# Expert rows added to the residuals in DRAM by indirect DMA, in place of a gated sum at the end

## The chip, the cores and the metric

One core of a Trainium2 chip runs the kernel. The metric is the device time of one execution in microseconds. Three runs of the kernel before took 359.0, 355.85 and 358.68 us; the median is 358.68.

## What is computed

The input x is [8, 192, 16, 16]: 8 images of 256 tokens with C = 192 channels, 2048 tokens in all, float32. One block of a transformer is computed:

```
x = x + window_attention(layernorm_over_channels(x))      # 8x8 windows, 12 heads of 16, relative bias
t = tokens of x                                            # [2048, 192]
s = layernorm(t) @ gate_w + gate_b                         # 6 experts
(s1, e1), (s2, e2) = the two greatest of s
g1, g2 = softmax(s1, s2)
expert(e, v) = gelu(v @ w1[e] + b1[e]) @ w2[e] + b2[e]     # 192 -> 768 -> 192, erf gelu
out = t + g1 * expert(e1, layernorm(t)) + g2 * expert(e2, layernorm(t))
```

The result goes back to the layout [8, 192, 16, 16].

## The kernel before

**Engines and queues.** The program is written out by hand, one instruction stream for each engine: PE (matmul and transpose), DVE, ACT, POOL and SP. Each stream runs in its own order, and waits on semaphores are all that orders one against another. SP issues nearly all plain transfers, POOL the indirect ones. No planner moves anything: what stands behind a waiting instruction in a stream waits too.

**Attention.** The tokens are cut into NT = 16 tiles of 128. Work goes in slots (`slot_`, one in each engine's stream): in slot s the scores of tile s are made, tile s + 2 is brought in, tile s - 1 (`last`) is weighed and projected, and tile s - 2 (`old`) is normalized once more and routed. Slots 4 to 13 stand in a hardware loop, two to a round; the others are written out. In DVE's slot the order is: the greatest scores (`greatest`, L796), the new tile, the scores less the greatest, the old tile's normalized rows (`rows_of`, L809), the weighted values (`weighed`, L823 and L827), the new tile's normalization, the logits, the place numbers (`places_of`, L834), the choice of experts (`choose`, L842 to L853), the residual (`residual`, L859), the slot numbers of the old tile's rows (`places_found`, L865 to L872) and the moments (`moments`, L878 and L883). The residual stays in SBUF, in `ytok`, to the end. SP's slot loads an input tile and pieces of the experts' weights.

**Routing.** Each token gives two rows of ROW = 194 numbers: 192 normalized values, a number that says where the expert's result is to go (2 x token + k, as an integer), and one unused. POOL scatters them by indirect DMA into the DRAM tensor `routed`, sorted by expert (L486). ACT copies the second row from the first (`second_row`, L601). The difference of the two greatest logits is collected in `gtmp`. After the last tile, ACT makes one exponential of all 16 tiles' differences (L664), and DVE makes both gates from it in three operations (L988 to L992), between the block table (L964 to L985) and the first expert block. Rows that only pad a block carry the number SKIP, which is out of bounds, so the transfer leaves them out.

**Experts.** NBLK = 37 blocks of 128 rows of one expert each. SP loads a block's rows (L418), PE turns them, DVE splits them in parts (`x_parts`), PE multiplies up, ACT makes the gelu, PE turns and multiplies down (`down`), ACT takes the low part of the result out of PSUM (`ylow_`), POOL adds b2 (`add_b2`, L525), DVE adds the other part (`y_out`, L1023), and POOL scatters the 128 rows by indirect DMA into the DRAM tensor `made` [4096, 192] (`store_rows`, L530). There are two buffers of y rows; DVE's `y_out` waits for the scatter of two blocks before.

**End.** When all scatters have landed, SP loads `made` back in 8 transfers, one an image (L434). For each tile DVE makes residual + g1 * row + g2 * row (`gated`, L1055), PE turns the result (L1368), ACT copies it out of PSUM (L703), and SP stores it (L437).

Of the kernel before, what the change touches and what calls it, by code (L numbers as in the profile page):

```python
# [6 lines left out]
B, C, IMG = 8, 192, 16  # L7
# [15 lines left out]
SKIP = 1 << 20  # L23
# [31 lines left out]
def constants():  # L55
# [16 lines left out]
    place = 2 * (p[:, None, None] + P * np.arange(NT)[None, :, None]) + np.arange(2)[None, None, :]  # L72
    places = np.concatenate([place.reshape(P, 2 * NT), np.full((P, 1), SKIP)], 1).astype(np.int32)
# [3 lines left out]
def program(nc, x, wqT, wkT, wvT, woT, wo_b, relT, coords, gate_w, gate_b, w1, b1, w2, b2,  # L77
# [7 lines left out]
    made = nc.dram_tensor("made", [2 * N, C], f32, kind="Internal").ap()  # L85

    with ExitStack() as ctx:
# [8 lines left out]
        places = sb("places", [P, 2 * NT + 1], i32)  # L96
# [74 lines left out]
        gates = sb("gates", [P, 2, NT])  # L171
        gtmp = sb("gtmp", [P, NT])
# [12 lines left out]
        ring = sb("ring", [P, NBLK], i32)  # L185
        dest = [sb(f"dest{n}", [P, 1], i32) for n in range(2)]

        free = [arena[:, n * 4 * P:(n + 1) * 4 * P] for n in range(4)] + [bias[:, :, :, :].bitcast(f32).rearrange("p t a b -> p (t a b)"), hid, raw1[0], raw1[1]]
        oc = [part[0:CH, 0:4 * P].rearrange("p (k n) -> p k n", k=2) for part in free]
        back = w2s[:, 0:NT, :].bitcast(f32)  # L190
        z = [prob[n % 2][:, n // 2 * 3:n // 2 * 3 + 3, :].rearrange("p a b -> p (a b)") for n in range(4)]
# [74 lines left out]
        p_tot, v_tab, v_gate, a_gate, s_pad = (sem(n) for n in ("p_tot", "v_tab", "v_gate", "a_gate", "s_pad"))  # L266
# [4 lines left out]
        v_lo, v_bxh, v_bx, v_ring, v_yrow = (sem(n) for n in ("v_lo", "v_bxh", "v_bx", "v_ring", "v_yrow"))  # L271
# [5 lines left out]
        v_z1, v_z, p_z, a_z = (sem(n) for n in ("v_z1", "v_z", "p_z", "a_z"))  # L277
# [40 lines left out]
        made_v = made.rearrange("(b t p k) c -> b p t (k c)", b=B, p=P, k=2)  # L318
# [4 lines left out]
        def _(sp):  # L323
# [109 lines left out]
            for b in range(B):  # L433
                sp.dma_start(back[:, 2 * b:2 * b + 2, :], made_v[b]).then_inc(s_back[b], 16)  # L434
            for b in range(B):
                sp.wait_ge(a_z, b + 1)
                sp.dma_start(out_v[b], oc[b]).then_inc(s_out, 16)  # L437
# [3 lines left out]
        def _(pool):  # L441
# [56 lines left out]
            pool.tensor_copy(padrow[:, C:C + 1].bitcast(i32), places[:, 2 * NT:2 * NT + 1]).then_inc(g_dst, 2)  # L498
# [18 lines left out]
            bound = pool.to_reg(2 * N - 1)  # L517

            pool.wait_ge(v_tab, TABLE)
            pool.wait_ge(s_b2, 16)  # L520

# [5 lines left out]
            def store_rows(b, par):  # L527
                add_b2(b, par)
# [8 lines left out]
            if NBLK % 2:  # L537
                store_rows(NBLK - 1, 0)
# [859 lines left out]
```

## Time and profile before

| what | value |
|---|---|
| runs | 359.0, 355.85, 358.68 us, median 358.68 |
| profiled execution | 355.0 us, of which the span from first to last instruction is 353.2 |
| granted clock of PE over the span | 0.942 |
| PE busy | 311.4 us, 88% |
| PE weight load busy | 284.8 us, 81% |
| DVE busy | 235.0 us, 67% |
| ACT busy | 170.6 us, 48% |
| POOL busy | 157.3 us, 45% |
| chain that ended last | PE 82%, DVE 7%, DMA 4%, issue 3% |
| the scatters into `made`, POOL L530 | 37, 994 ns each on POOL |
| bytes moved by DMA | 26.94 MB, 76 GB/s on average |

Attention lasts to about 156 us, the first expert block begins at 163, the last product of the experts ends at 330, and the end lasts from 335 to 353. Busy time is that of an engine's own instructions; issuing a transfer doesn't count, except for POOL's indirect ones, where POOL makes the descriptors. "Issue" in a column of waits is time in which the engine waited for nothing that the trace shows. A wait for several semaphores is put down to the one that came last.

### The profile page before, as it was taken

How to read it: one execution, taken by the hardware profiler on the slowest of the kernel's cores; microseconds unless marked ns; L12 is line 12 of the kernel's file. 1: busy time of each engine (PE TensorE's matmuls, PEld its weight loads, DVE VectorE, ACT ScalarE, POOL GpSimd, SP SyncE). 2: the span in 40 equal slices, each digit the busy share in tenths (PEclk: the TensorE clock that was granted, in tenths of full speed). 3: DMA queues.
4: the chain of work that ended last, by engine and by line, in shares of the span. 5: the costliest groups of instructions: out<-in, count | busy, mean ns of one | idle time of the engine just before them, and what ended most of it. 6: DMA issues, size and time to landing. Idle time of an engine off the chain costs nothing.

```text
span 353.2 us, 10645 instructions
## 1 busy us (share of the span) xinstructions
PE 311.4 (88%) x3048; PEld 284.8 (81%) x3049; DVE 235.0 (67%) x870; ACT 170.6 (48%) x391; POOL 157.3 (45%) x203
## 2 busy tenths in 40 slices
PE   4999999999999998603999999999999999999245
PEld 4788888888888887502899999999999999999222
DVE  7965688878878787763466666666666666665265
ACT  1354766767657676420444444444444444444123
POOL 0783347776676765570023333333333333334400
PEclk9999999999999999955999999999999999999855
DMA  5765112332222304011111111111111111110096
GB/s 125 203 180 159 58 60 83 89 105 89 67 89 67 107 28 137 23 56 46 24 30 46 45 44 45 45 45 47 35 45 45 34 45 45 45 35 22 24 328 206
DMA packets 25614, 26.94 MB, mean 76 GB/s; under 512 B 4241, under 2 KB 22898, under 8 KB 25594
## 3 DMA queue, kind: packets, MB, share of 16 engines
q1 hardware_dynamic: 21850, 20.20, 19.9%
q0 software_dynamic: 3312, 6.33, 5.2%
q8 instruction: 11, 0.18, 0.2%
q10 hardware_dynamic: 432, 0.15, 0.2%
q14 instruction: 9, 0.07, 0.1%
HBM read 18.05 MB, written 9.08 MB: 77 GB/s over the span
## 4 chain that ended last, share of the span: by engine, by line
PE 82%; DVE 7%; DMA 4%; issue 3%; POOL 1%; ACT 1%; SPq 1%; DVEq 0%; POOLq 0%; ACTq 0%
PE bank L1068 37%; PE up_ps L1068 25%; PE up_ps L1323 7%; DVE soft L1055 3%; PE up_ps L1145 3%; PE bank L1097 2%; PE up_ps L1137 2%; PE bank L1302 1%; PE bank L1137 1%; PE bank L1105 1%; PE bank L1303 1%; DMA w2s<-made 1%; PE bank L1191 1%; DMA gw<-in_gate_w 1%; DMA routed<-row,slot 1%
## 5 line engine op out<-in xcount | busy, mean ns | idle before, releaser
L530 POOL DMA_INDIRECT made<-row,dest x37 | 36.8, 994 | 97.8 <-DVE row L1023 97.8
L1068 PE MATMUL bank<-w2s,split 128*128 x444 | 72.0, 311 | 1.4 <-DVE split L1014 1.4
L1068 PEld LDWEIGHTS bank<-w2s,split 128*128 128x128 f32 x444 | 64.2, 189 | 1.7 <-issue 1.6
L1014 DVE TENSOR_TENSOR split<-up_ps,split 128x384 fp32r<-128x384 f32 x74 | 37.8, 553 | 41.7 <-ACT split L677 41.7
L670 ACT ACTIVATE soft<-up_ps 128x768 f32<-128x768 f32 x37 | 30.0, 812 | 44.7 <-PE up_ps L1068 44.7
L1068 PE MATMUL up_ps<-w1h,split 128*128 x148 | 41.8, 364 | 1.7 <-DVE split L1009 1.5
L677 ACT ACTIVATE split<-up_ps 128x384 fp32r<-128x384 f32 x74 | 32.3, 489 | 11.3 <-PE up_ps L1323 11.3
L486 POOL DMA_INDIRECT routed<-row,slot x32 | 32.8, 1025 | 9.4 <-issue 9.4
L684 ACT ACTIVATE soft<-bank 128x192 f32<-128x192 f32 x37 | 12.3, 332 | 43.7 <-PE bank L1068 23.1
L1323 PE MATMUL up_ps<-cst,soft 128*128 128x128 f32 x222 | 30.3, 272 | 0.6 <-ACT soft L670 0.6
L525 POOL TENSOR_TENSOR soft<-soft,b2all 128x192 f32<-128x192 f32 x37 | 22.6, 611 | 17.5 <-ACT soft L684 16.7
L1068 PEld LDWEIGHTS up_ps<-w1h,split 128*128 128x128 f32 x148 | 25.2, 194 | 2.3 <-issue 2.3
L1003 DVE CAST split<-bank 128x128 fp32r<-128x128 f32 x37 | 10.8, 292 | 24.1 <-PE bank L1303 24.1
L1323 PEld LDWEIGHTS up_ps<-cst,soft 128*128 128x128 f32 x222 | 24.6, 140 | 0.9 <-ACT soft L670 0.9
L1068 PE MATMUL up_ps<-w1e,split 66*128 x74 | 25.3, 342 | 0.0
L1068 PE MATMUL up_ps<-w1l,split 128*128 x74 | 25.3, 341 | 0.0
L1068 PE MATMUL up_ps<-w1m,split 128*128 x74 | 25.2, 340 | 0.0
L446 POOL TENSOR_SCALAR veps<-mv 128x1 f32<-128x1 f32 x32 | 7.6, 238 | 39.2 <-DVE mv L883 30.1
L448 POOL TENSOR_TENSOR rstd<-veps,half_neg 128x1 f32<-128x1 f32 x32 | 18.3, 572 | 2.7
L1368 PE MATMUL bank<-cst,soft 128*96 128x128 f32 x32 | 8.7, 428 | 10.9 <-DVE soft L1055 10.9
L1068 PE MATMUL bank<-xnT,wq 96*96 96x128 f32 x128 | 17.9, 284 | 0.0
L1068 PE MATMUL bank<-xnT,wk 96*96 96x128 f32 x128 | 17.9, 283 | 0.0
(183 smaller groups left out, 710.4 us busy)
## 6 DMA issues: line engine op xcount, KB each, us to landing
row<-routed SPq DMA_DIRECT2D x37, 97.0 KB, 1.9
raw<-in_w SPq DMA_DIRECT2D x12, 288.0 KB, 4.2
w2s<-made SPq DMA_DIRECT2D x8, 384.0 KB, 6.1
raw<-in_w SPq DMA_DIRECT2D x12, 192.0 KB, 3.4
raw<-in_w SPq DMA_DIRECT2D x6, 384.0 KB, 2.9
xin<-in_x SPq DMA_DIRECT2D x8, 96.0 KB, 2.0
arena<-in_x SPq DMA_DIRECT2D x8, 96.0 KB, 2.0
out<-arena SPq DMA_DIRECT2D x4, 192.0 KB, 3.6
```

Source lines behind the costliest of these rows:

```text
L448: pool.tensor_tensor(rstd_[:, :], veps_[:, :], half_neg[:, :], ALU.pow).then_inc(g_r, 1)
L486: pool.indirect_dma_start(out=routed[:, :], out_offset=bass.IndirectOffsetOnAxis(ap=slot[t.par][:, k:k + 1], axis=0), in_=row[t.par][k][:, ...
L525: pool.tensor_tensor(ylow[par][:, :], ylow[par][:, :], b2all[:, bass.ds(e * C, C)], ALU.add).then_inc(g_b2, 1)
L530: pool.indirect_dma_start(out=made[:, :], out_offset=bass.IndirectOffsetOnAxis(ap=dest[par][:, :], axis=0), in_=yrow[par][:, 0:C], in_offs ...
L670: act.activation(hid.rearrange("p (n c) -> p n c", n=2), up_ps[:, 0:2, 0:HW_F], ACT.Gelu).then_inc(a_gelu, 1)
L677: act.activation(hTh[:, 3 * n:3 * n + 3, :], up_ps[:, 2 + n, 0:3 * P].rearrange("p (a b) -> p a b", a=3), ACT.Copy).then_inc(a_hi, 1)
L684: act.activation(ylow[par][:, :], bank_y(par)[:, C:2 * C], ACT.Copy).then_inc(a_ylow, 1)
L1003: dve.tensor_copy(xh, first)
L1014: dve.tensor_tensor(hTl[:, 3 * n:3 * n + 3, :], up_ps[:, 2 + n, 0:3 * P].rearrange("p (a b) -> p a b", a=3), hTh[:, 3 * n:3 * n + 3, :].bi ...
L1055: dve.scalar_tensor_tensor(out=sum_, in0=back[:, t, k * C:(k + 1) * C].rearrange("p (k c) -> p k c", k=2), scalar=gates[:, k, t:t + 1], in ...
L1068: return pe.matmul(o, a, b_, start=start, stop=stop)
L1323: ins = pe.transpose(up_ps[:, 2 + f // 3, (f % 3) * P:(f % 3 + 1) * P], hid[:, f * P:(f + 1) * P], ident)
```

## The change

Each row now carries the token's number and its gate, both as float32. The gates are made tile by tile, in the attention slots: ACT makes the exponential of one tile's difference (`gate_exp`), and DVE's `places_found` makes 1 + e, the reciprocal (first gate) and the product (second gate) straight into the rows. `places_of` copies one number, not two, and stands ahead of the row write in `rows_of`; ACT's copy of the second row takes one column more. The collected gates and their four operations behind the last tile are gone.

SP stores the residual of each tile to the DRAM tensor `acc` [2048 + 128, 192] (`keep_residual`, 16 stores, each behind a wait for the tile's residual and ahead of that slot's weight loads). POOL waits once for all of them.

In the experts' stage DVE's `y_out` multiplies the sum by the gate (a second operation over 192 columns, behind a wait for the first, and one more copy of a column). POOL's indirect DMA adds the rows to `acc` in place of writing them to `made` (`compute_op=ALU.add`). Two blocks can hold rows of the same token, so POOL now waits for the landing of the block before, ahead of each add. Padding rows carry the numbers 2048 to 2175 and are added to the 128 spare rows of `acc`.

At the end SP loads `acc` (half the bytes of `made`), PE turns what was loaded, ACT and DVE copy every other image out of PSUM, with four banks in place of two, and SP stores.

```diff
+            def keep_residual(t):
+                if not t.there():
+                    return
+                sp.wait_ge(v_y, t.n + 1)
+                sp.dma_start(res_v[bass.ds(t.n, 1), :, :, :].rearrange("a p k c -> (a p) k c"),
+                             halves(token(t.n))).then_inc(s_res, 16)
             def slot_(i, r):
                 load_x(Tile(i, r + 4))
+                keep_residual(Tile(i, r - 1))
...
-                sp.dma_start(back[:, 2 * b:2 * b + 2, :], made_v[b]).then_inc(s_back[b], 16)
+                sp.dma_start(back[:, 2 * b:2 * b + 2, :], acc_v[b]).then_inc(s_back[b], 16)
...
-            def store_rows(b, par):
+            def store_rows(b, par, before):
                 add_b2(b, par)
+                if not isinstance(b, int) or b >= 1:
+                    pool.wait_ge(s_made[1 - par], before)
                 wait_apart(pool, v_yrow, b + 1)
                 pool.indirect_dma_start(
-                    out=made[:, :], out_offset=bass.IndirectOffsetOnAxis(ap=dest[par][:, :], axis=0),
-                    in_=yrow[par][:, 0:C], in_offset=None, bounds_check=bound, oob_is_err=False).then_inc(s_made[par], 16)
+                    out=acc[:, :], out_offset=bass.IndirectOffsetOnAxis(ap=dest[par][:, :], axis=0),
+                    in_=yrow[par][:, 0:C], in_offset=None, compute_op=ALU.add).then_inc(s_made[par], 16)
...
+            def gate_exp(t):
+                act.wait_ge(v_gap, t.n + 1)
+                act.activation(gexp[t.par][:, :], gap[t.par][:, :], ACT.Exp).then_inc(a_gexp, 1)
...
                 if new.there():
                     xn_flip(new)
+                if old.there():
+                    gate_exp(old)
...
                 dve.wait_ge(g_rs2, t.n + 1)
                 if t.after(2):
                     dve.wait_ge(s_scat[t.par], 32 * t.pair)
+                places_of(t)
...
-                for k in range(2):
-                    dve.tensor_copy(row[t.par][k][:, C:C + 1].bitcast(i32), places[:, bass.ds(2 * t.n + k, 1)])
+                dve.tensor_copy(row[t.par][0][:, C:C + 1], places[:, bass.ds(t.n, 1)])
...
             def places_found(t):
+                first, second = (row[t.par][k][:, C + 1:ROW] for k in range(2))
+                dve.wait_ge(a_gexp, t.n + 1)
+                dve.tensor_scalar(gsum[t.par][:, :], gexp[t.par][:, :], 1.0, None, ALU.add).then_inc(v_gsum, 1)
                 dve.wait_ge(p_pos, t.n + 1)
...
+                dve.wait_ge(v_gsum, t.n + 1)
+                dve.reciprocal(first, gsum[t.par][:, :]).then_inc(v_gone, 1)
                 dve.tensor_tensor(seen[:, :], seen[:, :], cnt[t.par][:, :], ALU.add).then_inc(v_seen, 1)
+                dve.wait_ge(v_gone, t.n + 1)
+                dve.tensor_tensor(second, gexp[t.par][:, :], first, ALU.mult)
...
-                dve.tensor_copy(dest[par][:, :], ring[:, bass.ds(b, 1)])
-                dve.tensor_tensor(yrow[par][:, 0:C], bank_y(par)[:, 0:C], ylow[par][:, :], ALU.add).then_inc(v_yrow, 1)
+                kept = ring[:, bass.ds(b, 1), :].rearrange("p a n -> p (a n)")
+                dve.tensor_copy(gate[par][:, :], kept[:, 1:2])
+                dve.tensor_tensor(yrow[par][:, 0:C], bank_y(par)[:, 0:C], ylow[par][:, :], ALU.add).then_inc(v_ysum, 1)
+                dve.tensor_copy(dest[par][:, :], kept[:, 0:1])
+                dve.wait_ge(v_ysum, b + 1)
+                dve.tensor_scalar(yrow[par][:, 0:C], yrow[par][:, 0:C], gate[par][:, :], None, ALU.mult).then_inc(v_yrow, 1)
...
-            dve.wait_ge(v_gate, 3)
-            for t in range(0, NT, 2):
-                for k in range(2):
-                    gated(t, k)
-                    gated(t + 1, k)
+            for b in range(1, B, 2):
+                dve.wait_ge(p_z, 2 * b + 2)
+                dve.tensor_copy(oc[b], bank[b % 4][0:CH, :].rearrange("p (k n) -> p k n", k=2)).then_inc(v_z, 1)
```

## Rows read from the trace of the kernel before

**Rows 1.** Busy time by stretch; (x) counts instructions, PEclk is the granted clock share.
```profile
60.00:140.00 80.00, 78.04 (x1145) 67.80 (x1144) 64.29 (x256) 54.69 (x149) 55.07 (x73) 1.00 0.28 87
...
165.00:339.00 174.00, 162.65 (x1108) 160.26 (x1108) 100.48 (x368) 74.64 (x148) 59.40 (x74) 0.97 0.15 44
339.00:353.20 14.20, 8.71 (x32) 4.55 (x32) 10.19 (x31) 4.74 (x8) 0.00 (x0) 0.50 0.81 269
```

**Rows 2.** Order of time, DVE, one attention slot; start, length, line, [idle before <-releaser].
```profile
109.55 0.37 DVE L859 TENSOR_TENSOR ytok<-bank,ytok 128x200 f32 x1 [0.26 <-PE bank L1068]
...
110.18 0.36 DVE L878 BATCH_NORM_STATS2 st<-ytok 128x6 f32 x1
...
113.59 0.37 DVE L809 TENSOR_SCALAR row<-ytok,mv,rstd 128x192 f32 x1
114.04 0.23 DVE L823 RECIPROCAL inv<-bank 128x12 f32<-128x12 f32 x1
114.30 0.36 DVE L827 TENSOR_TENSOR osb<-bank,inv 128x192 f32<-128x192 f32 x1
...
115.70 0.17 DVE L842 MAX8 top<-lg 128x8 f32<-128x8 f32 x1 [0.15 <-issue]
...
116.49 0.17 DVE L853 TENSOR_TENSOR cnt<-pick 128x6 bf16<-128x6 f32 x1
```

**Rows 3.** Order of time, PE, the same slot.
```profile
113.09 0.89 PE L1068 MATMUL bank<-vbd,soft 128*64 128x34 f32 x24
...
114.84 0.38 PE L1191 MATMUL bank<-cst,osb 128*96 128x128 f32 x2
...
115.75 0.94 PE L1068 MATMUL bank<-wo,oT 96*128 96x200 f32 x4
116.75 0.17 PE L1068 MATMUL up_ps<-cnt,earlier 128*128 128x6 bf16 x1
```

**Rows 4.** Chain of work that ended last, the end; start, length, what.
```profile
332.81 2.11 DMA made<-row,dest
...
334.94 3.52 DMA w2s<-made
...
350.04 0.59 ACT raw L703
```

**Rows 5.** DMA issues; count, KB each, median us from issue to landing.
```profile
row<-routed SPq DMA_DIRECT2D x37, 97.0 KB, 1.9
...
b2all<-in_b SPq DMA_DIRECT2D x1, 576.0 KB, 4.3
...
out<-raw SPq DMA_DIRECT2D x2, 192.0 KB, 2.1
```

**Rows 6.** Costliest groups on the page, PE at the end.
```profile
L1368 PE MATMUL bank<-cst,soft 128*96 128x128 f32 x32 | 8.7, 428 | 10.9 <-DVE soft L1055 10.9
```

**Rows 7.** Order of time, DVE, one experts' block.
```profile
244.14 0.35 DVE L1023 TENSOR_TENSOR row<-bank,soft 128x192 f32<-128x192 f32 x1
245.64 1.02 DVE L1014 TENSOR_TENSOR split<-up_ps,split 128x384 fp32r<-128x384 f32 x2 [1.15 <-ACT split L677]
```

**Rows 8.** Order of time, POOL, the same block.
```profile
245.29 0.99 POOL L530 DMA_INDIRECT made<-row,dest  x1 [2.60 <-DVE row L1023]
```

**Rows 9.** Order of time, DVE, the last blocks' rows.
```profile
322.08 0.35 DVE L1023 TENSOR_TENSOR row<-bank,soft 128x192 f32<-128x192 f32 x1
...
331.66 0.35 DVE L1023 TENSOR_TENSOR row<-bank,soft 128x192 f32<-128x192 f32 x1
```

**Rows 10.** Order of time, ACT, the gates' exponential.
```profile
155.04 0.22 ACT L664 ACTIVATE gates<-gtmp 128x16 f32<-128x16 f32 x1 [0.60 <-DVE gtmp L845]
```

**Rows 11.** Order of time, SP's queue, the table's load.
```profile
136.66 0.28 SPq L408 DMA_DIRECT2D arena<-in_table_d  x1
```

**Rows 12.** Order of time, DVE, the end of attention.
```profile
150.98 0.36 DVE L859 TENSOR_TENSOR ytok<-up_ps,ytok 128x200 f32<-128x200 f32 x1
...
156.27 0.15 DVE L964 TENSOR_TENSOR upto_f<-bank,cst 1x6 f32<-1x6 f32 x1 [0.22 <-PE bank L1068]
```

More of the change, by code:

```diff
@@ L71, in constants @@
                             np.arange(NBLK) * P]).astype(np.float32)[None, :]
-    place = 2 * (p[:, None, None] + P * np.arange(NT)[None, :, None]) + np.arange(2)[None, None, :]
-    places = np.concatenate([place.reshape(P, 2 * NT), np.full((P, 1), SKIP)], 1).astype(np.int32)
+    places = (p[:, None] + P * np.arange(NT + 1)[None, :]).astype(np.float32)
     return c, table, places
@@ L170, in program @@
         slot = [sb(f"slot{n}", [P, 2], i32) for n in range(2)]
-        gates = sb("gates", [P, 2, NT])
-        gtmp = sb("gtmp", [P, NT])
+        gap, gexp, gsum = ([sb(f"{name}{n}", [P, 1]) for n in range(2)] for name in ("gap", "gexp", "gsum"))
         tot_i, nb_i = (sb(n, [1, E], i32) for n in ("tot_i", "nb_i"))
@@ L184, in program @@
         ylow = [prob[n][:, 6:9, :].rearrange("p a b -> p (a b)") for n in range(2)]
-        ring = sb("ring", [P, NBLK], i32)
+        ring = sb("ring", [P, NBLK, 2])
         dest = [sb(f"dest{n}", [P, 1], i32) for n in range(2)]
+        gate = [sb(f"gate{n}", [P, 1]) for n in range(2)]
         free = [arena[:, n * 4 * P:(n + 1) * 4 * P] for n in range(4)] + [bias[:, :, :, :].bitcast(f32).rearrange("p t a b -> p (t a b)"), hid, raw1[0], raw1[1]]
         oc = [part[0:CH, 0:4 * P].rearrange("p (k n) -> p k n", k=2) for part in free]
-        back = w2s[:, 0:NT, :].bitcast(f32)
-        z = [prob[n % 2][:, n // 2 * 3:n // 2 * 3 + 3, :].rearrange("p a b -> p (a b)") for n in range(4)]
+        back = w2s[:, 0:NT // 2, :].bitcast(f32).rearrange("p a (h c) -> p (a h) c", h=2)
         bank = [ctx.enter_context(nc.psum_tensor(f"bank{n}", [P, 512], f32)) for n in range(4)]
@@ L276, in program @@
         s_table = sem("s_table")
-        v_z1, v_z, p_z, a_z = (sem(n) for n in ("v_z1", "v_z", "p_z", "a_z"))
+        p_z, a_z, v_z = (sem(n) for n in ("p_z", "a_z", "v_z"))
         s_out = sem("s_out")
@@ L515, in _ @@
                 slot_(s // 2, s % 2)
[L517 removed]
             pool.wait_ge(v_tab, TABLE)
             pool.wait_ge(s_b2, 16)
+            pool.wait_ge(s_res, 16 * NT)
             def add_b2(b, par):
@@ L620, in slot_ @@
                     xn_flip(new)
+                if old.there():
+                    gate_exp(old)
                 if soon.there():
@@ L661, in _ @@
                 slot_(s // 2, s % 2)
-            act.wait_ge(v_gap, NT)
-            act.activation(gates[:, 1, :], gtmp[:, :], ACT.Exp).then_inc(a_gate, 1)
             def gelu(b):
@@ L699, in _ @@
                 blk(b, b % 2)
-            for b in range(B):
+            for b in range(0, B, 2):
                 act.wait_ge(p_z, 2 * b + 2)
-                act.activation(oc[b], bank[2 + b % 2][0:CH, :].rearrange("p (k n) -> p k n", k=2),
-                               ACT.Copy).then_inc(a_z, 1)
+                act.activation(oc[b], bank[b % 4][0:CH, :].rearrange("p (k n) -> p k n", k=2), ACT.Copy).then_inc(a_z, 1)
         @block.vector
@@ L890, in slot_ @@
                     logits_of(old)
-                    places_of(old)
                     choose(old)
@@ L910, in slot_ @@
                     logits_of(old)
-                    places_of(old)
                     choose(old)
@@ L985, in _ @@
             then(dve.tensor_scalar(off_i[:, :], off_f[:, :], float(PADROW), None, ALU.min))
-            dve.wait_ge(a_gate, 1)
-            dve.tensor_scalar(gtmp[:, :], gates[:, 1, :], 1.0, None, ALU.add).then_inc(v_gate, 1)
-            dve.wait_ge(v_gate, 1)
-            dve.reciprocal(gates[:, 0, :], gtmp[:, :]).then_inc(v_gate, 1)
-            dve.wait_ge(v_gate, 2)
-            dve.tensor_tensor(gates[:, 1, :], gates[:, 1, :], gates[:, 0, :], ALU.mult).then_inc(v_gate, 1)
             dve.memset(xe[REST:REST + 2, :].bitcast(f32), 1.0)
```

57 lines of the change are left out of this document (25 added, 32 removed).

## The prediction

> **What bounds the kernel now.** I read the busy time by stretch first, to see which engine sets each stage [rows 1]. From 60 to 140 us (attention) PE is busy 78.0 of 80 us and DVE 64.3; from 165 to 339 (experts) PE 162.7 of 174, DVE 100.5, POOL 59.4; in the last 14.2 us PE stands at the lower of its two clocks (0.50) and DVE is the busiest engine. PE sets the first two stages and has room in neither, so what the change adds on DVE and POOL there is free only while it stays inside their idle time. The end is another matter: nothing covers it, and it is where the change takes work away.
>
> The attention stage is tighter than those sums say. One slot of DVE [rows 2] beside the same slot of PE [rows 3] shows a ring: DVE adds the residual (109.55), runs on to the reciprocal (114.04) and the weighted rows (114.30, ended 114.66); PE turns those at 114.84, makes the output projection at 115.75, and DVE's next residual waits for that. The reciprocal started 0.06 after PE's product ended (113.09 + 0.89 = 113.98) and 0.08 after DVE's own preceding write ended (113.59 + 0.37 = 113.96). PE took the rows 0.18 after they were ready, of which some 0.06 is the handing over. So the ring has about 0.2 us of slack a slot, though DVE idles for 20% of the stage.
>
> **The end.** Now: the last scatter of expert rows is issued at 332.81 and has landed 2.11 later; the first load back lands 3.52 after its issue at 334.94; DVE gates and sums, PE turns, ACT's last copy runs at 350.04 for 0.59 [rows 4], and the span ends at 353.2, 2.57 behind it. The change removes all 32 DVE operations here and halves each load to 192 KB. First load: between 2.1 us (what a 192 KB store takes [rows 5]) and 3.52 (a 384 KB load); I take 2.5, nearer the transfer of equal size. PE: the 32 transposes are busy 8.7 us in groups of four, 1.09 a group, one lasting 0.43 [rows 6]; starts in a group are therefore (1.09 - 0.43) / 3 = 0.22 apart, and a group behind another costs 0.88. Eight groups, 7.0 us. The loads keep ahead (before, 384 KB was never later than DVE's 1.3 us a pair), and the copies out of PSUM, 0.59 each and now shared by ACT and DVE, keep up too. So 334.94 + 2.5 + 7.0 + 0.6 + 2.6 = 347.6: **5.5 us less**. Bounds: 3.52 for the first load and the mean 269 GB/s of this stretch [rows 1] for the 3.1 MB in and out leave 4 us; the first load at 2.1 and PE back at full clock for the last groups give 6.5.
>
> **What comes before it: the adds in a row.** Each add must now have landed before the next is issued. In the steady stretch DVE's row of a block ends at 244.14 + 0.35 = 244.49 and POOL's transfer is issued at 245.29, 0.80 later [rows 7, 8]. A block lasts 4.35 us (the stretch from 165 to the last product at 329 holds 37 of them, less the first one's start), so nothing waits while an add takes L below 4.35 - 0.80 = 3.55 from issue to landed. L isn't in this trace. Below: 2.11, the plain write of the same rows. Above: a read of 97 KB and then the write in series, 1.9 + 2.11 = 4.0 [rows 4, 5]. I can name nothing that makes an add faster than the write. A transfer overlaps the fixed parts of its read and its write, so I take the middle, 3.0. The experts' loop then hides it.
>
> In one sentence from the page: the Trainium skill, DMA: Bandwidth & Descriptors, "Latency and other measured facts", puts an HBM access at 0.2 us on average and 2 us at high load, which as an estimate would make L 2.3 or 4.1. No run here shows it yet; my sum doesn't use it.
>
> The last blocks come faster than the steady ones, as PE has no next block to fill them with: DVE's rows end at 322.43 and, three blocks on, 332.01 [rows 9]. The gate puts a small copy (0.1) ahead of DVE's sum and a 192-wide multiply behind it, priced as the like L809, 0.37 [rows 2]: 0.45 in all. In the loop that lies in DVE's 1.15 us of idle time before L1014 [rows 7]. At the end it is bare. Block 33's add is issued at 322.43 + 0.45 + 0.80 = 323.68, and each next one at least L + 0.80 later, so the last is issued at the later of 332.01 + 0.45 + 0.80 = 333.26 and 323.68 + 3 (L + 0.80). With L = 3.0 that is 335.08, landed 338.08 against 334.92 before: **3.2 us more**. With L = 2.11 it is 0.45 more, with L = 3.55 5.4 more. The writes of before waited for their rows alone; that freedom goes.
>
> **Attention.** DVE loses one of its two place copies and moves the other ahead of the row write; after the residual it gains the add of one, the reciprocal and the second gate. Small independent operations stand 0.07 to 0.15 apart; two of the three wait for the one before, so I count 0.26 between the residual and the moments (before, 0.63 from 109.55 to 110.18) and 0.07 for the moved copy: 0.33 before the weighted rows, against 0.2 of slack. The other way, the choice of experts gets rid of about 0.14, because MAX8 at 115.70 stood behind both copies and a wait, and PE's counting (116.75) starts 0.09 behind `cnt` (116.49 + 0.17). I take 0.1 us a slot over the 14 slots with an old tile: **1.4 more**. Bounds: 0 where the slack takes all, 0.33 x 14 = 4.6 where it takes none. ACT's gate exponential, at most the 0.22 us of the one it replaces [rows 10], follows a flip that ends after the gap is there and lies in ACT's waits for PE; a lost cover would cost up to 0.2 a slot, inside the upper bound. The scatters on POOL and the 193-wide row copy stay as they are.
>
> In the last slots no PE work covers DVE: the moments come 0.26 later twice, the place copies give 0.1 back. **0.5 more**, bounds 0.2 and 1.
>
> **SP's queue.** The residual stores, 16 of 98 KB, are small beside the bandwidth, but SP is in order and each waits for the residual: what stands behind it is the weight loads. They leave behind the slot's residual (109.55 + 0.37 = 109.92 [rows 2]) where they left early in the slot, and ACT uses them at the end of the next slot, about 7.3 us later (eleven slots in the 80 us), against some 3 to 4 us of landing: hidden. At the tail it bites: the load of b2 and behind it the table, issued at 136.66 now [rows 11], will leave behind the store for the last residual (150.98 + 0.36 [rows 12]), so about 151.9 and 152.4. The table, behind 576 KB that take 4.3 us to land [rows 5], is needed by L964 at 156.27. It may be there in time or 0.7 late, and the 576 KB pass through while the last scatters land; I take **0.3 more**, bounds 0 and 1.5. The three gate operations that fall away between the table and the first block lie under the first row load and give nothing.
>
> **Sum.** -5.5 + 3.2 + 1.4 + 0.5 + 0.3 = -0.1 us on the profiled execution's 355.0 (span 353.2 and 1.8 around it). That execution is at the low end of the runs shown (median 358.68, another at 355.85), so for the median of new runs I say 357.5, a little under the old one.
>
> **Rivals.**
> *The adds become the bound* (slower). Place: POOL's wait for the previous landing, in each block. It decides from L = 3.55. At L = 4.0 a block takes 4.8 instead of 4.35, 0.45 x 33 = 15 us; the last three intervals 14.4 against 9.6, and 1.9 for the last landing: 22 late, 20 with the other terms less the 5.5 gained: about 375 on this execution; at L = 3.8 about 365. For it speaks that an add is a read and a write on the same bytes; against, that the plain write leaves 1.4 us of room. It is also what the skill's high-load figure would give. 0.22.
> *Adds nearly as fast as writes* (faster). With L = 2.3 the last lands 0.6 late, and where the slots' slack holds (0 to 0.5), the total is -5.5 + 0.6 + 0.5 + 0 = -4.4: 350.6, or 354 on the median's scale. It is what the skill's average figure would give. For it: fixed parts dominate in a transfer of 98 KB. 0.18.
> *DVE becomes the bound of the attention ring* (slower by a little). If the slack is only apparent, 4.6 in the slots and 1 at the tail: -5.5 + 3.2 + 4.6 + 0.5 + 1 = +3.8, 358.8 on this execution. Against: two waits for PE in each slot. 0.13.
> *The forecast's case*, L from 2.5 to 3.55 and 0 to 3 in the slots: from -3.5 to +4.5, that is 354 to 362 on the median's scale. 0.47.
>
> **How the numbers follow.** 1% is 3.6 us, about what this kernel's measurement can tell from no change. Faster by more: most of the second rival and the lower edge of the forecast, 0.20. Slower by more: the first rival, about half of the third, the upper edge of the forecast, 0.35. Within: 0.45. The range of 352.5 to 370 leaves out the fastest corner (0.05) and the first rival from L about 3.85 up (0.12).
>
> **What would show it.** Time from an add's issue to landed: near 3.0; in the experts' loop POOL should still be released by DVE's row, and PE stay at 4.35 a block. At the end, POOL's last three adds should each be released by a DMA and stand 3.8 apart, the last landing 3 us later after the last product than now, and the way from the first load to the end should be 12.7 instead of 18.3 us. In attention, 60 to 140 us of before should take 81 to 82, with PE idle before its turn of the weighted rows. An add over 3.55, PE stalls for y rows in the loop, or the table's wait above 1 us would make the prediction wrong.

## The result

The changed kernel takes 362.53 us (median of 4 runs, 361.79 to 363.85) against 358.84 for the kernel before. The ratio is 1.017, with a 95% interval of 1.012 to 1.022; measured again later, 1.018 (1.011 to 1.024). All ratios here compare executions in the faster of a kernel's two states only, which is why this one isn't the 1.010 of the two medians. The changed kernel is slower. The forecast was no change; the time lies inside the stated range, the direction does not agree. The profiled execution took 363.85 us, its span is 362.0 (before: 355.0 and 353.2). Single executions of either kernel spread over 5 to 8 us.

Busy time by stretch, changed kernel (length, PE, PEld, DVE, ACT, POOL, granted clock, DMA share, GB/s), to lay beside [rows 1]:

```profile
60.00:140.00 80.00, 77.20 (x1108) 66.15 (x1108) 64.95 (x277) 56.00 (x159) 54.60 (x75) 1.00 0.33 95
165.00:339.00 174.00, 163.98 (x1109) 160.08 (x1110) 121.39 (x454) 74.62 (x148) 79.06 (x73) 0.96 0.28 42
339.00:362.00 23.00, 6.09 (x35) 4.46 (x34) 4.29 (x12) 2.70 (x5) 4.02 (x4) 0.70 0.57 150
```

PE is nearly as busy as before in the first two, DVE has 21 us more in the experts' stage and POOL 20 us more, and the last stretch has grown from 14.2 to 23 us although it holds less work. Busy shares don't say why; marks at the ends of the stages do. From the timelines of both profiled executions:

| from one mark to the next | before | changed | difference |
|---|---|---|---|
| start to the second `rmax` | 35.61 | 39.45 | +3.84 |
| second to last `rmax`, the slots | 104.63 | 106.49 | +1.86 |
| last `rmax` to the first expert rows on PE | 23.20 | 25.63 | +2.43 |
| these to the start of PE's last down product | 165.03 | 165.85 | +0.82 |
| this to the first load of the end | 6.47 | 11.87 | +5.40 |
| first load of the end to the end | 18.26 | 12.71 | -5.55 |
| sum | 353.2 | 362.0 | +8.8 |

**The end and the adds ahead of it.** The chain that ended last, changed kernel (start, length, what):

```profile
332.76 3.50 DMA acc<-row,dest
...
337.09 3.56 DMA acc<-row,dest
...
341.47 3.57 DMA acc<-row,dest
...
345.86 3.42 DMA acc<-row,dest
...
351.77 4.65 DMA w2s<-acc
```

Against [rows 4] the plain scatter of 2.11 us stands here four times over, at 3.4 to 3.6 us each, 4.3 to 4.4 apart: from 332.76 to the first load at 349.29 no piece of another engine's computation is on the chain, and PE, done with its last product at 339.4, waits 12.47 us. The DMA issues (KB, us to landing) show the same for all 37, first in the changed kernel, then in the kernel before:

```profile
acc<-row,dest POOLq DMA_INDIRECT x37, 3.5
...
b2all<-in_b SPq DMA_DIRECT2D x1, 576.0 KB, 4.6
```

```profile
made<-row,dest POOLq DMA_INDIRECT x37, 2.4
```

An add lands 3.5 us after its issue (3.4 to 3.7), a plain scatter of before after 2.4 in the median. POOL itself is longer at it (start, length, line, idle before):

```profile
328.42 1.56 POOL L538 DMA_INDIRECT acc<-row,dest  x1 [2.23 <-DMA acc<-row,dest]
329.45 1.17 POOL L531 TENSOR_TENSOR soft<-soft,b2all 128x192 f32<-128x192 f32 x1
...
337.09 1.56 POOL L538 DMA_INDIRECT acc<-row,dest  x1 [2.14 <-DMA acc<-row,dest]
```

The records of the indirect DMA have grown from 0.99 [rows 8] to 1.56 us; b2's addition, which starts 1.03 behind it, lasts 1.16 instead of 0.61. And in half of the blocks POOL is released by the landing of the block before (20 of 37), not by DVE's row: 3.5 + 0.8 = 4.3 is PE's own pace of 4.35 a block.

Behind the first load PE turns the rows in two stretches:

```profile
351.83 4.04 PE L1369 MATMUL bank<-cst,w2s 128*96 128x128 f32 x20 [12.47 <-DMA w2s<-acc]
...
356.46 1.69 PE L1369 MATMUL bank<-cst,w2s 128*96 128x128 f32 x12 [0.58 <-DMA w2s<-acc]
```

The 32 transposes take 6.3 us, with a wait for a load among them, and with the granted clock at 0.50 up to 355 and at 1.00 from 356 on; behind the last copy (358.19 + 0.69) it is 3.1 us to the end.

**The slots.** DVE in one slot of the changed kernel and the start of the next, to lay beside [rows 2]:

```profile
114.56 0.37 DVE L872 TENSOR_TENSOR ytok<-bank,ytok 128x200 f32 x1 [0.23 <-PE bank L1067]
114.85 0.14 DVE L877 TENSOR_SCALAR gsum<-gexp 128x1 f32<-128x1 f32 x1
...
115.03 0.17 DVE L884 RECIPROCAL row<-gsum 128x1 f32<-128x1 f32 x1
...
115.22 0.16 DVE L887 TENSOR_TENSOR row<-gexp,row 128x1 f32<-128x1 f32 x1
...
115.48 0.36 DVE L898 BATCH_NORM_STATS2 st<-ytok 128x6 f32 x1
...
118.89 0.14 DVE L847 COPY row<-places 128x1 f32 x1
...
119.24 0.23 DVE L837 RECIPROCAL inv<-bank 128x12 f32<-128x12 f32 x1
119.50 0.36 DVE L841 TENSOR_TENSOR osb<-bank,inv 128x192 f32<-128x192 f32 x1
```

From the residual to the moments it is 0.92 us now against 0.63; the copy of the place number is 0.06. From the residual to the weighted rows it is 4.94 against 4.75.

**Behind the last slots.** DVE waits 2.18 us for the scatters of two tiles before, ahead of the last tile's row:

```profile
158.07 0.36 DVE L872 TENSOR_TENSOR ytok<-up_ps,ytok 128x200 f32<-128x200 f32 x1
...
162.05 0.15 DVE L847 COPY row<-places 128x1 f32<-128x1 f32 x1 [2.18 <-DMA routed<-row,slot]
```

SP issued the load of b2 in that time, right behind the store of the last residual:

```profile
159.06 0.61 SPq L413 DMA_DIRECT2D b2all<-in_b  x1
```

**The start.** The first 33 us hold no changed work, and yet 3.8 us arose there. The same eight products of PE, first in the changed kernel, then in the kernel before:

```profile
31.51 1.92 PE L1067 MATMUL bank<-xnT,wq 96*96 96x128 f32 x8
```

```profile
30.60 1.04 PE L1068 MATMUL bank<-xnT,wq 96*96 96x128 f32 x8
```

1.92 against 1.04 us: by the length of its products PE ran at about half speed until 37.7 us in one execution and until 29.5 in the other, although the granted clock is shown as 1.00 in both stretches.

### The profile page after: what moved, and what is told of

The parts are those of the page before. It is cut to its first block, busy times and chain, and to the rows that moved or that the text cites. A ratio compares the mean times of both kernels' runs of the same rounds, so it can differ in the third digit from the quotient of the medians.

```text
span 362.0 us, 10798 instructions
## 1 busy us (share of the span) xinstructions
PE 315.5 (87%) x3048; PEld 288.0 (80%) x3049; DVE 247.2 (68%) x945; ACT 170.5 (47%) x402; POOL 179.1 (49%) x203
## 4 chain that ended last, share of the span: by engine, by line
PE 79%; DMA 7%; DVE 7%; issue 3%; POOL 1%; SPq 1%; ACT 0%; POOLq 0%; ACTq 0%; DVEq 0%
PE bank L1067 36%; PE up_ps L1067 24%; PE up_ps L1322 6%; DMA acc<-row,dest 4%; PE up_ps L1144 3%; PE bank L1096 2%; PE up_ps L1136 2%; DMA w2s<-acc 1%; PE bank L1301 1%; PE bank L1104 1%; PE bank L1302 1%; PE bank L1136 1%; PE bank L1190 1%; DMA routed<-row,slot 1%; DMA osb<-in_relT 1%
## 5 line engine op out<-in xcount | busy, mean ns | idle before, releaser
L538 POOL DMA_INDIRECT acc<-row,dest x37 | 57.7, 1559 | 82.5 <-DMA acc<-row,dest 44.0
L531 POOL TENSOR_TENSOR soft<-soft,b2all 128x192 f32<-128x192 f32 x37 | 42.5, 1148 | 16.0 <-ACT soft L698 16.0
L1067 PE MATMUL bank<-xnT,wq 96*96 96x128 f32 x128 | 18.8, 293 | 0.0
L1067 PE MATMUL bank<-xnT,wk 96*96 96x128 f32 x128 | 18.8, 293 | 0.0
L1369 PE MATMUL bank<-cst,w2s 128*96 128x128 f32 x32 | 5.7, 346 | 13.1 <-DMA w2s<-acc 13.1
```

The source lines that it names most:

```text
L531: pool.tensor_tensor(ylow[par][:, :], ylow[par][:, :], b2all[:, bass.ds(e * C, C)], ALU.add).then_inc(g_b2, 1)
L538: pool.indirect_dma_start(out=acc[:, :], out_offset=bass.IndirectOffsetOnAxis(ap=dest[par][:, :], axis=0), in_=yrow[par][:, 0:C], in_offse ...
L1067: return pe.matmul(o, a, b_, start=start, stop=stop)
```

## The experiments

Marks are those of the table above.

**The kernel before once more.** No edit.

> The kernel before once more, for its start. In the changed kernel's profile PE stood at the lower clock from 29.5 to 37.7 us, before any changed instruction, and everything behind was 3.85 us later than in the profile of before, where PE rose at 29.4. Theory (the rise is a matter of the execution, not of the change): executions of this kernel show both starts, its time is near 355 where DVE's second rmax begins near 35.6 us and near 359 where it begins near 39.4. Rival (the change causes the late rise): this kernel always starts at 35.6 and no run of it with the early start is above 357.

Measured: 359.04 us, and an early start: second `rmax` at 36.20. The executions of the kernel before over all sets of runs lie between 354.2 and 362.2, most near 355 or near 360.5. So an execution above 357 can have an early start: this one lost 2.0 us between the first expert rows and the last down product (167.02 instead of 165.03) and 1.5 behind the last `rmax` (24.71). The expected pairing of late start and long time isn't right; slow stretches of PE fall in three places. (The "lower clock" of the expectation is read from the length of PE's products alone; the column of the granted clock shows 1.00 there.) The second measurement of the changed kernel, further down, takes this up.

**The adds replaced by plain writes.** This leaves out the sum of a token's rows.

```diff
-                    in_=yrow[par][:, 0:C], in_offset=None, compute_op=ALU.add).then_inc(s_made[par], 16)
+                    in_=yrow[par][:, 0:C], in_offset=None).then_inc(s_made[par], 16)
```

> The changed kernel with its indirect DMAs writing the rows to acc in place of adding them (the sum of a token's rows is left out); all waits stay. Theory (the price is the add's own landing time, 3.5 us against 2.1, with 0.8 us to the next issue): landed in 2.1 to 2.3 us, POOL released by DVE's rows in every block of the loop, the last landing 5 us after the last product of PE instead of 9.9, and 5 to 6 us less in all: about 357. Rival (it is the wait for the previous landing as such, whatever the transfer does): the last landing stays over 8 us behind the last product and the time within 2 us of 362.5.

Measured: 356.93 us over 10 runs, ratio to the kernel before 1.005 (1.001 to 1.009); by the two ratios it is 1.2%, 4.4 us, faster than the changed kernel. Landings and POOL:

```profile
acc<-row,dest POOLq DMA_INDIRECT x37, 2.4
```

```profile
329.35 0.99 POOL L538 DMA_INDIRECT acc<-row,dest  x1 [2.60 <-DVE row L1037]
...
336.08 0.98 POOL L538 DMA_INDIRECT acc<-row,dest  x1 [1.87 <-DMA acc<-row,dest]
...
339.31 0.98 POOL L538 DMA_INDIRECT acc<-row,dest  x1 [1.62 <-DVE row L1037]
```

With every wait in place POOL is released by DVE's row in 36 of 37 cases, its DMA record is back at 0.98 us, and from the last down product to the first load it is 7.49 us instead of 11.87. So the wait alone costs little (7.49 against 6.47 in the kernel before, with some 0.35 for the gate in it); it is the length of an add, waited for in a row, that costs. By the marks, from the first expert rows to the first load it is 173.3 against 177.7 us, also 4.4, and all of it lies behind the last down product: the stretch ahead of that took 165.81, as in the changed kernel. The slots stayed at 106.45. This profile has an early start (35.20) and the two of the changed kernel late ones, so part of the difference in time can be the start; the marks are free of it.

**b2 and the table loaded ahead of the last two residual stores.**

```diff
             for s in range(2 * E - 2, LAST):
+                if s == NT - 1:
+                    sp.dma_start(b2all[:, :], b2.rearrange("e c -> (e c)").partition_broadcast(P)).then_inc(s_b2, 16)
+                    sp.wait_ge(s_bias, NGRP)
+                    sp.dma_start(c_all, table_d).then_inc(s_table, 16)
                 slot_(s // 2, s % 2)
-            sp.dma_start(b2all[:, :], b2.rearrange("e c -> (e c)").partition_broadcast(P)).then_inc(s_b2, 16)
-            sp.wait_ge(s_bias, NGRP)
-            sp.dma_start(c_all, table_d).then_inc(s_table, 16)
```

> The changed kernel with the loads of b2 (576 KB) and of the block table put ahead of the last two residual stores on SP's queue. Theory (the 576 KB now pass while the last scatters of attention land, and the last tile's rows wait for those): the wait of the last row write for its scatter falls from 2.2 us to about 1, the first expert rows come 1.3 to 1.5 us earlier, 361 in all. Rival (the scatter is late for another reason, the clock or POOL): no change, 362.5 within 0.5.

Measured: 362.95 us, ratio 1.018 (1.011 to 1.026): no gain that the time shows. The last tile's row came 3.2 us behind the last residual instead of 4.05 (and 2.62 in the kernel before), the stretch to the first expert rows took 24.97 instead of 25.63. b2 was issued at 146.70 here and had landed long before these scatters, so the load's share of the 1.43 us is about 0.85, half of what was expected, and some 0.6 remain while the last residual is still stored beside the scatters. This run doesn't decide by its time; the next but one does more.

**Waiting only where the expert is another.** DVE compares each block's expert with that of the block before and puts the count that POOL has to wait for in a small table.

```diff
-                if not isinstance(b, int) or b >= 1:
+                if isinstance(b, int) and 1 <= b < 4:
                     pool.wait_ge(s_made[1 - par], before)
+                elif not isinstance(b, int) or b >= 4:
+                    need = pool.value_load(need_i[0:1, bass.ds(b, 1)], min_val=16, max_val=16 * (NBLK // 2 + 1))
+                    pool.wait_ge(s_made[1 - par], need)
```

> The changed kernel, but POOL waits for the landing of the block before only where that block has another expert (tokens of one expert's blocks differ), and otherwise for the block two before; five to six waits are left of 36. Theory (serial landings cost 0.8 in the loop and 5.4 at the end): adds still take about 3.5 us to land, the last landing is 4.5 + 0.45 + 1.4 = 6.3 us behind the last product instead of 9.9, the loop is 0.8 shorter: 4.4 us less, about 358. Rival (the adds are bound in the DMA engines or in POOL's descriptors, so that overlapping them only makes each longer): landings grow to 5 us and more, and the time falls by under 1.5 us.

Measured: 358.60 us, ratio 1.011 (1.000 to 1.021). Landings stay at 3.5. The last two adds:

```profile
336.21 3.47 DMA acc<-row,dest
...
340.51 3.48 DMA acc<-row,dest
```

From the first expert rows to the last down product it took 164.87 instead of 165.85, which is within what this stretch varies by from profile to profile. From there to the first load it took 10.67 instead of 11.87, not 8.3: of the three serial landings one was left. The trailing block holds no rows at all and its expert number was 6 in the comparison, before it is cut to 5; so it waited for block 35, 3.5 + 0.8 behind it. The time met its forecast by luck: the marks give 2.2 us, and this profile started early (36.22 against 39.45). The rival isn't tested: with the waits gone the adds still stood at least 3.8 us apart and landed in 3.5, so no two of them overlapped.

**All residuals in two transfers behind the first row loads.**

```diff
-                keep_residual(Tile(i, r - 1))
...
             load_rows(1, 1)
+            for k in range(2):
+                sp.dma_start(acc[0:N, k * CH:(k + 1) * CH].rearrange("(t p) c -> p t c", p=P),
+                             ytok[:, :, k * CG:k * CG + CH]).then_inc(s_res, 16)
```

> The changed kernel with all residuals stored in two transfers behind the first two row loads of the experts, in place of one a tile in the attention slots; b2 and the table load then leave SP's queue as early as in the kernel before. Theory (two thirds of the loss behind the last slots are the b2 load beside the scatters, none of the loss in the slots is SP's): attention from the second to the last rmax stays at 106.5 us (104.6 before), the way from the last rmax to the first expert rows falls from 25.6 to about 24, 361 in all. Rival 1 (the stores in the slots cost DVE or PE something, by SBUF or DMA): the slots fall back to 104.6. Rival 2 (1.57 MB beside the first row loads delay these): the first blocks come later and the time rises to 364.

Measured: 359.05 us, ratio 1.011 (1.007 to 1.014), so 2.3 us less than the changed kernel by the ratios. The slots stay at 106.49: the 16 stores cost the slots nothing. The last tile's row now follows the last residual by 2.68 us, as in the kernel before (2.62), where the changed kernel has 4.05: with b2 and the residual stores out of the way those 1.4 us come back whole. By the run before last about 0.85 of them are b2's; the rest would be the stores', which this run takes away too. The row loads gave some of it back: PE waited 7.37 us for the first rows against 6.84, and the stretch took 25.13 instead of 25.63. The marks give 1.4 less 0.5 to 0.9 of it (PE's half-speed spell falls differently in this stretch), the time more than that. From the second `rmax` to the end the profiles differ by 1.0 us (321.6 against 322.6), and this one started early (35.91), so 2.3 holds a part of the start.

**No gates.** ACT's exponential and DVE's three operations are left out, so the rows carry gates of 0.

```diff
-                dve.tensor_scalar(gsum[t.par][:, :], gexp[t.par][:, :], 1.0, None, ALU.add).then_inc(v_gsum, 1)
...
-                dve.reciprocal(first, gsum[t.par][:, :]).then_inc(v_gone, 1)
...
-                dve.tensor_tensor(second, gexp[t.par][:, :], first, ALU.mult)
```

> The changed kernel without the gates: ACT's exponential of each tile and DVE's add, reciprocal and product in places_found are left out, the gates in the rows stay 0. Theory (the ring residual, DVE, weighted rows, PE, residual has 0.2 us of slack and these three operations use it up): the slots from the second to the last rmax fall from 106.5 to between 104.6 and 104.9, the time by 2 to 2.5 us with the tail's share. Rival (the stores or the moved place copy make the slots longer): they stay above 106.

Measured: 359.16 us, ratio 1.012 (1.003 to 1.020). The second and the last `rmax`:

```profile
35.14 0.96 DVE L808 TENSOR_REDUCE rmax<-up_ps 128x12 f32<-128x768 f32 x1
...
140.47 0.96 DVE L808 TENSOR_REDUCE rmax<-up_ps 128x12 f32<-128x768 f32 x1
```

105.33 us in the slots: 1.16 of the 1.86 us are these operations, 0.70 are left, more than expected. What is left of the change there is the place copy ahead of the row, and SP's stores. Behind the slots, from the last `rmax` to the last residual, it took 11.54 us instead of 12.13.

**Padding rows left out.**

```diff
+    places[:, NT] = SKIP
...
-                    in_=yrow[par][:, 0:C], in_offset=None, compute_op=ALU.add).then_inc(s_made[par], 16)
+                    in_=yrow[par][:, 0:C], in_offset=None, bounds_check=bound, oob_is_err=False,
+                    compute_op=ALU.add).then_inc(s_made[par], 16)
```

> The changed kernel with padding rows numbered out of bounds and left out by the indirect DMA, as in the kernel before. Of the 37 blocks the last holds padding alone and the one ahead of it 17 rows. Theory (an add's time to landing goes mostly by its rows): block 36 lands in 2.0 to 2.4 us, block 35 in 2.2 to 2.8, full blocks in 3.5, 1.8 to 2.4 us less in all: about 360.5. Rival (it is POOL's descriptors and the fixed way to DRAM and back): all adds stay at 3.3 to 3.5 and the time at 362.5.

Measured: 361.75 us, ratio 1.015 (1.008 to 1.023). The chain at the end:

```profile
341.39 3.46 DMA acc<-row,dest
...
345.67 2.70 DMA acc<-row,dest
```

Block 36, which adds nothing, still takes 2.70 us; block 35 with its 17 rows takes 3.46, as long as a full one. The empty block also splits the price of an add: the same block landed after 2.11 us as a plain scatter [rows 4], so 0.59 of the difference is there without any row, as much as POOL's record is longer by (1.56 against 0.99). The theory holds for the empty block alone, the rival is nearer: 17 rows or 128, an add that touches DRAM takes 3.5. The gain is 0.8 us at the end (11.05), not 2.

**Three edits together:** late residuals and padding left out as above, and waits only for another expert, now compared after the cut to 5 (the line of the run with the conditional waits, and what stands in its place).

```diff
-            dve.tensor_tensor(same_f[:, 1:NBLK], exp_f[:, 1:NBLK], exp_f[:, 0:NBLK - 1], ALU.is_equal).then_inc(v_same, 1)
+            dve.tensor_tensor(same_f[:, 1:NBLK], exp_i[:, 1:NBLK], exp_i[:, 0:NBLK - 1], ALU.is_equal).then_inc(v_same, 1)
```

> The changed kernel with three edits together: all residuals stored behind the first row loads; POOL waits for the landing of the block before only where its expert is another; padding rows skipped. Theory: from 358.6 (the waits alone) 1.3 less for block 36, which now waits no longer for block 35, 1 less for its shorter landing, 1 to 1.5 less for b2 beside the last scatters: 355 to 356, at or a little under the kernel before. Rival (the parts share one gain): no better than 358.

Measured over 12 runs: 357.60 us, ratio 1.004 (1.000 to 1.009), some 2 us more than expected. From the last down product to the first load: 9.28. The adds come 3.8 apart:

```profile
335.49 1.56 POOL L549 DMA_INDIRECT acc<-row,dest  x1 [1.59 <-DMA acc<-row,dest]
...
339.26 1.55 POOL L549 DMA_INDIRECT acc<-row,dest  x1 [1.58 <-DMA acc<-row,dest]
...
343.03 1.56 POOL L549 DMA_INDIRECT acc<-row,dest  x1 [1.59 <-DMA acc<-row,dest]
```

The rows name a landing, but it isn't what POOL waits for here: 335.49 + 3.5 is 339.0, 0.3 ahead of the next issue, where a landing that is waited for comes 0.8 ahead (332.76 + 3.50 and 337.09 in the changed kernel). And yet before the change the last scatters were 2.9 to 3.7 apart. POOL's b2 addition and DVE's gate copy in this run show the reason (the changed kernel's own trace has the same wait, 1.44 us at 334.98):

```profile
336.51 1.17 POOL L539 TENSOR_TENSOR soft<-soft,b2all 128x192 f32<-128x192 f32 x1
```

```profile
337.71 0.15 DVE L1053 COPY gate<-ring 128x1 f32<-128x1 f32 x1 [1.00 <-POOL soft L539]
```

DVE waits for POOL's b2 addition, which stands on POOL behind the indirect DMA of the block before: 1.03 + 1.16 on POOL, 0.8 on DVE and 0.8 to the issue are 3.8. That is a second ring, behind the landing, which POOL's longer work and the gate have widened: with 0.62 for b2 and no gate in DVE's row it was 2.9 (323.23 to 326.13 in the kernel before). No run takes one of these parts away; the next one makes DVE's longer.

**DVE's slot freed.** In addition, ACT writes exp(gap) and exp(-gap) straight into the two rows, DVE makes 1 / (1 + that) in `y_out`, and the place copy goes back behind the logits.

```diff
+                for k in range(2):
+                    ins = act.activation(row[t.par][k][:, C + 1:ROW], gap[t.par][:, :], ACT.Exp, scale=(1.0, -1.0)[k])
...
+                dve.tensor_scalar(gsum[par][:, :], kept[:, 1:2], 1.0, None, ALU.add).then_inc(v_gsum, 1)
...
+                dve.reciprocal(gate[par][:, :], gsum[par][:, :]).then_inc(v_gone, 1)
```

> The combined kernel, and in the attention slots DVE gives back what the change added: ACT writes exp of the gap and of its negative straight into the two rows, DVE makes the gate of a block's rows as 1 / (1 + that) in the experts' stage (two small operations in y_out), and the place copy stands behind the logits again. Theory (the slots were longer by DVE's operations between the residual and the weighted rows, the experts' loop has room for them): from the second to the last rmax 104.6 to 105.0 us instead of 106.5, y rows 0.1 later at the end, 1.5 to 2 us less than the combined kernel's 357.6, so 355.5 to 356, level with the kernel before. Rival 1 (ACT's two exponentials delay its copies of values and rows instead): the slots stay over 106. Rival 2 (DVE's longer y_out delays the split in the loop): PE's blocks grow from 4.4 us.

Measured over 12 runs: 356.01 us against 357.09 for the kernel before, ratio 0.999 (0.995 to 1.004). The marks of the slots:

```profile
38.16 0.96 DVE L827 TENSOR_REDUCE rmax<-up_ps 128x12 f32<-128x768 f32 x1
...
142.89 0.96 DVE L827 TENSOR_REDUCE rmax<-up_ps 128x12 f32<-128x768 f32 x1
```

104.73 us: 1.76 of the 1.86 us are back, so the first rival falls. As the late stores alone had left the slots at 106.49, what the run without gates had not brought back goes with the place copy. The stretch to the last down product took 166.6 us, within what the kernel before shows (165.0 and 167.0), so the second rival isn't borne out. At the end the longer `y_out` shows:

```profile
337.38 1.55 POOL L549 DMA_INDIRECT acc<-row,dest  x1 [1.73 <-DMA acc<-row,dest]
...
341.29 1.56 POOL L549 DMA_INDIRECT acc<-row,dest  x1 [1.73 <-DMA acc<-row,dest]
```

The adds stand 3.9 apart instead of 3.8, as the second ring wants it with two more operations of DVE in it, and from the last down product to the first load it is 9.99 us instead of 9.28. This version is level with the kernel before; it doesn't beat it by what can be measured.

**The changed kernel once more.**

> The changed kernel itself again, for its start. Theory (a late or early rise of PE's speed at the start belongs to the execution): some executions start early, the second rmax near 35.5 us, and take 359.5 to 360; the others 362 to 364; against the kernel before 1.3 to 1.7% over many runs. Rival (in this kernel the rise is always late): no run under 361.

Measured: 363.37 us over 6 runs, 359.89 to 365.58, ratio 1.018 (1.011 to 1.024). The profiled execution started late again (39.64), and every stretch behind it repeats the first profile's to 0.25 us (165.61 to the last down product). One run is under 361, as the theory wants, but no profile caught the changed kernel starting early. Kernels whose instruction streams are the same as its up to the block table started early (36.22 with the conditional waits, 35.20 with plain writes) and others like them late (39.47 with padding left out, 39.81 with b2 early). Of the twelve profiles six started early, five late and one between.

## Why the prediction was wrong

**What it got right.** The end in its size: 5.5 us less forecast, 5.55 measured. The first load is as forecast (2.5 us from 349.29 to the first transposition at 351.83); behind it the agreement is in part luck. The transposes took 6.3 us instead of 7.0, as the granted clock rose to 1.00 in them, although a load held them up by 0.58 where the prediction had the loads keep ahead; and the last copy and the last store took 3.8 instead of 3.2. The mechanism ahead of the end: 0.8 us from a release to the next issue, and a chain of 3 (L + 0.8). Put L = 3.5 into it and the last landing comes 5.2 us later than before; measured are 5.4. The experts' loop hides the adds: L lies just under the 3.55, POOL is released by a landing in 20 of 37 blocks and not by DVE's row as forecast, but the stretch is only 0.8 us longer, and it was as long with plain writes (165.81) and longer in the second profile of the kernel before (167.02), so that no part of it is shown to be the adds'. SP's stores in the slots are hidden.

**The step that failed: the size of L.** The prediction took 3.0, "the middle" between 2.11 and 4.0. Measured are 3.5. The half microsecond counts four times over: 3.2 becomes 5.2, and 5.4 are measured. Of the 5.1 us between the prediction's sum (-0.1) and the two profiles without their start (+5.0), 2.2 are this term, 1.6 the stretch behind the slots, 0.5 the slots and 0.8 the experts' stretch. Both halves of the argument for the middle were weak. The lower bound of 2.11 us was read from the last scatter of the chain, and that is the trailing block, of whose rows the kernel before writes none; the median of the same transfer was 2.4, and the page gave it. With 2.4 in both bounds the middle would have been 3.35 and this term 4.6. That the read and the write of an add overlap by half stood on no row. Where padding adds nothing the empty block takes 2.70 against 3.46 for the others, so the difference was there to be seen. And nothing was set down for POOL: POOL's record of an indirect DMA that adds lasts 1.56 us instead of 0.99, which is half of the 1.1 us between 2.4 and 3.5. The plain-write run puts both back at once; the empty block (2.11 plain, 2.70 as an add) shows POOL's half by itself.

**Too small as well:** the stretch behind the slots, 0.5 and 0.3 forecast, 2.43 measured. The parts by the marks: SP's transfers beside the last scatters 1.4 (2.62 to 4.05 between the last residual and the last row; back at 2.68 with the residuals late, at 3.20 with b2 alone moved), so about 0.85 for b2's load and the rest with the last residual's store, where the prediction had named the load, priced it at 0.3 and bounded it at 1.5; from the last `rmax` to the last residual 1.4, of which about 0.6 are DVE's longer slots (12.13 falls to 11.54 without the gate operations) and 0.8 a slow spell of PE (one more output projection takes 1.70 us instead of 0.95; the granted clock over this way is 0.68, before 0.89). This spell isn't shown to belong to the change: the kernel before has it in its second profile too, with 12.38 us for the same way at 0.60. 0.4 came back between the last row and the first expert rows, presumably the gate operations that fell away: the prediction had given them nothing.

**The slots** were forecast at 1.4 and measured at 1.86. The ring is borne out: without the gate operations 1.16 come back, with the place copy also out of it 1.76. So are the 0.2 us of slack, roughly: the change added 0.29 (0.92 less 0.63) and 0.06 to DVE's way and 0.13 a slot came out, which as an estimate leaves 0.22 taken up.

**The reference.** The sum stood on a profiled execution of 355.0 us and the prediction moved the median to 357.5 by judgement. The 3.8 us at the start, the second largest increase of the table, are PE's speed in a stretch where both kernels do the same. Without it the two profiles differ by 5.0 us, 1.4%. By the ratios the change costs 1.7%, 6 us; the profiles leave about 1 us of that unaccounted for. All executions on record, 58 of the kernel before and 10 of the changed one, have means of 357.5 and 363.0, 5.4 us or 1.5% apart, and the one short execution of the changed kernel (359.89) lies 4.9 above the profiled one of before. Whether the changed kernel starts late more often than the other isn't settled: the kernels with the same first stage show both.

The chances followed the wrong L. With L = 3.5 and b2's load at its upper bound, and every other term as forecast, the sum is -5.5 + 5.2 + 1.4 + 0.5 + 1.5 = +3.1 us, 0.9%: at the line, where "slower" would have been the forecast to lean to. The slots (0.5 more) and DVE's longer slots behind them carry it over. Two of the rivals' sums are off by about 1 us as well, without weight for the forecast: with the terms given, the first at L = 4.0 comes to some 18.5 us and not 20, and the second, at 350.6, is 353 on the median's scale.

## What to carry to other kernels

When operations become a chain, the chain's link is priced before anything else: a bound that is read from one row must be read from a row that does the whole work, and its uncertainty is to be multiplied by the number of links in the sum, not left as a range beside it. An order between updates is only needed where they can meet: waiting only where the expert changes took most of the landings out of the end, and what came next was a ring between two engines that had been hidden by them. Work that is moved out of an uncovered end into a pipelined stage isn't free in 20% of idle time; it costs little where it isn't between two engines' hand-overs. The slots got 1.8 us back once the gate's arithmetic stood in the experts' stage and the place copy behind the logits; at the end, where the arithmetic lies in the second ring, it cost 0.7.

## What the runs showed of the hardware

- An indirect DMA that adds 128 rows of 768 bytes to DRAM lands in 3.5 us (3.4 to 3.7 over 37), a plain one of the same rows in 2.4 (2.3 to 2.6). POOL's record of it is 1.56 against 0.98 us. With 17 rows of 128 in bounds it still takes 3.46, with none 2.70, where a plain one with none in bounds took 2.11. The Trainium skill, DMA: Bandwidth & Descriptors, "Latency and other measured facts", gives 0.2 us for an HBM access on average and 2 us at high load; the difference of 1.1 here lies between them, and about half of it is POOL's (0.57 in its records, 0.59 for the empty block).
- What waits for the last scatters of 97 KB came 1.4 us later with a 576 KB load and a 96 KB store beside them, and 0.6 later with the store alone (4.05 and 3.20 against 2.62).
- The same eight products of PE take 1.04 or 1.92 us at 31 us into the execution, with the granted clock column at 1.00 in both. Which of the two it is differs between kernels with the same first stage, and is worth 3.8 us here.
